# Two more tiles of edges fetched row by row by the sync engine, and edge loads issued by ScalarE, in a one-core GNN layer

### Which function is being tuned?

```python
h = relu(layernorm(x))                                 # every node
z = concat([h[dst], h[src], edge_attr_64], axis=1)     # every edge, 192 wide
signal = softplus(batchnorm(z @ W_core.T + b_core))    # mean and variance over all edges
gate = sigmoid(batchnorm(z @ W_filter.T + b_filter))
out = x + h + segment_sum(gate * signal, dst)
```

### Which lines change?

`PAIR` = 2 tiles of turn 47 (the one before the last) are no longer gathered by GpSimd. Their 256 edges and the 40 of the short column, `MOVED` = 296, are fetched by the sync engine, both sides of seven edges a turn in turns 4 to 46: it reads fourteen row numbers into registers, issues fourteen DMAs of one row each into SBUF (`moved_list`), and two turns later stores the seven to DRAM (`moved_rows`). Near the end two DMAs bring them back to SBUF in the layout of tiles (`moved_ends`). Before, a row went straight from `x` to DRAM. The loads of `edge_attr` move, but for the first four turns, from the sync engine to ScalarE, ahead of `root_nodes`. The loops of GpSimd and of the sync engine are unrolled by four more turns, the former at its end and the latter at its start.

```diff
@@ -84,11 +84,11 @@
         eng.wait_ge(semaphores[turn.j], turn.count(16 * count))
-def run_turns(eng, body, looped, turns):
-
-    for j in range(RING):
-        body(Turn(eng, 0, j))
-    with eng.Fori(1, looped // RING) as i:
+def run_turns(eng, body, looped, turns, first=RING):
+
+    for k in range(first):
+        body(Turn(eng, k // RING, k % RING))
+    with eng.Fori(first // RING, looped // RING) as i:
         known = {}
         for j in range(RING):
             body(Turn(eng, i, j, known=known))
@@ -111,6 +111,10 @@
     KEPT = (G - 1) * P
     FIRST = (G - 2) * P
     WIDTH = P + LONG
+
+    PAIR = 2
+    MOVED = PAIR * P + LONG
+    EACH = 7
     HEAD = 2
     EARLY = (TURNS - 2) * G * P
     NODE_ROWS = N // P
@@ -185,7 +189,9 @@
         node_root = sb("node_root", [P, 2, R])
         newton = sb("newton", [P, 2, R])
         ends = sb("ends", [P, RING, G, 2, D])
-        column_idx = sb("column_idx", [1, LONG, 2], I32)
+        moved_idx = sb("moved_idx", [1, MOVED, 2], I32)
+        moved_list = sb("moved_list", [RING * EACH, 2 * D])
+        moved_ends = sb("moved_ends", [P, PAIR + 1, 2 * D])
         edge = sb("edge", [P, RING, G, D])
         mean_of = sb("mean_of", [P, P])
         centre_of = sb("centre_of", [P, P])
@@ -229,7 +235,7 @@
         def banks(name, shape):
             return [ctx.enter_context(nc.psum_tensor(f"{name}{b}", shape, F32)) for b in range(2)]
-        column_rows = nc.dram_tensor("column_rows", [LONG, 2 * D], F32).ap()
+        moved_rows = nc.dram_tensor("moved_rows", [MOVED, 2 * D], F32).ap()
         y_keep = nc.dram_tensor("y_keep", [D, TURNS * G * P], F32).ap()
         turned_ps = banks("turned_ps", [P, G * P])
@@ -303,9 +309,10 @@
         h_ready = sem("h_ready")
         y_kept = sem("y_kept")
         end_gathered = sem("end_gathered")
-        column_listed = sem("column_listed")
-        column_moved = sem("column_moved")
-        column_loaded = sem("column_loaded")
+        moved_listed = sem("moved_listed")
+        moved = sems("moved")
+        moved_kept = sems("moved_kept")
+        moved_loaded = sem("moved_loaded")
         end_turned = sem("end_turned")
         end_copied = sem("end_copied")
         end_centred = sem("end_centred")
@@ -362,12 +369,18 @@
         block = ctx.enter_context(nc.Block())
         LOOPED = NODE_TURNS - 1
         LATE = TURNS - 2
-        assert LOOPED // RING * RING - RING == LONG
+        assert MOVED <= EACH * (TURNS - 2 - RING)
         CONST_LOADED = 16 * (6 + 6 + 2 + 1)
         IDX_LOADED = 16 * 2
         CONST_MADE = 12
+        def load_edges(eng, t):
+            eng.dma_start(edge[0:LONG, t.j], edge_long[:, bass.ds(t.at(G), G), :]).then_inc(edges_loaded[t.j], 16)
+            tiles = G - 1 if t.is_number(TURNS - 1) else G
+            eng.dma_start(edge[LONG:P, t.j, 0:tiles, :], edge_short[:, bass.ds(t.at(G), tiles), :]).then_inc(
+                edges_loaded[t.j], 16)
+
         def load_long(eng, k, table, loaded):
             eng.dma_start(idx[0:LONG, k, 0:END], long_rows(table)[:, 0:END]).then_inc(loaded, 16)
@@ -385,14 +398,8 @@
                     wait_turn(sp, y_ready, t.back(RING), PIECES)
                     sp.dma_start(nodes[:, t.j, 0:rows, :], x_rows[:, bass.ds(t.at(R), rows), :]).then_inc(
                         nodes_loaded[t.j], 16)
-                if t.within(TURNS):
-
-                    wait_turn(sp, edge_turned, t.back(RING))
-                    sp.dma_start(edge[0:LONG, t.j], edge_long[:, bass.ds(t.at(G), G), :]).then_inc(
-                        edges_loaded[t.j], 16)
-                    tiles = G - 1 if t.is_number(TURNS - 1) else G
-                    sp.dma_start(edge[LONG:P, t.j, 0:tiles, :],
-                                 edge_short[:, bass.ds(t.at(G), tiles), :]).then_inc(edges_loaded[t.j], 16)
+                if isinstance(t.i, int) and t.within(RING):
+                    load_edges(sp, t)
             def store(t):
                 if not t.within(NODE_TURNS):
@@ -416,27 +423,70 @@
                 sp.dma_start(kept[0:D, t.j, 0:edges], y_keep[:, bass.ds(t.at(G * P), edges)]).then_inc(
                     keep_loaded[t.j], 16)
-            def move_edge(t):
-
-                if isinstance(t.i, int):
-                    return
-                edge_at = bass.ds(t.linear(RING, RING * t.shift + t.j - RING), 1)
+            def load_rows(t):
+
+                if isinstance(t.i, int) and (t.i == 0 or not t.within(TURNS - 1)):
+                    return []
+                start = first_moved(t)
+                count = min(EACH, MOVED - start) if isinstance(start, int) else EACH
+                if count <= 0:
+                    return []
                 _, rows = nc.values_load_multi_w_load_instructions(
-                    column_idx[0:1, edge_at, :].rearrange("o e s -> o (e s)"), engines=[mybir.EngineType.SP], min_val=0,
-                    max_val=N - 1, skip_runtime_bounds_check_because="each is the row of a node")
-                for side, row in enumerate(rows):
-                    sp.dma_start(column_rows[edge_at, side * D:(side + 1) * D], x[bass.ds(row, 1), :]).then_inc(
-                        column_moved, 16)
+                    moved_idx[0:1, bass.ds(start, count), :].rearrange("o e s -> o (e s)"),
+                    engines=[mybir.EngineType.SP], min_val=0, max_val=N - 1,
+                    skip_runtime_bounds_check_because="each is the row of a node")
+                return rows
+
+            def first_moved(t):
+                return t.linear(RING * EACH, EACH * (RING * (t.shift - 1) + t.j))
+
+            def fetch(t, rows, first):
+
+                for k, row in enumerate(rows, first):
+                    at = EACH * t.j + k // 2
+                    sp.dma_start(moved_list[at:at + 1, k % 2 * D:(k % 2 + 1) * D], x[bass.ds(row, 1), :]).then_inc(
+                        moved[t.j], 16)
+
+            def keep_fetched(t):
+                if isinstance(t.i, int) and (t.i <= 0 or not t.within(TURNS - 1)):
+                    return
+                start = first_moved(t)
+                count = min(EACH, MOVED - start) if isinstance(start, int) else EACH
+                if count <= 0:
+                    return
+                sp.wait_ge(moved[t.j], t.linear(32 * EACH, 32 * (EACH * t.shift - EACH + count)))
+                sp.dma_start(moved_rows[bass.ds(start, count), :], moved_list[EACH * t.j:EACH * t.j + count, :]).then_inc(
+                    moved_kept[t.j], 16)
             def turn(t):
+                if not isinstance(t.i, int) or t.within(TURNS - 1):
+                    keep_fetched(t.back(2))
+                if not isinstance(t.i, int) or 1 < t.i and t.within(TURNS - 1):
+                    sp.wait_ge(moved_kept[t.j], t.linear(16, 16 * (t.shift - 1)))
+                rows = load_rows(t)
                 store_kept(t.back(RING))
+                fetch(t, rows[:EACH], 0)
                 store(t.back(RING))
                 loads(t)
-                move_edge(t)
+                fetch(t, rows[EACH:], EACH)
                 if t.is_number(2):
-                    sp.wait_ge(column_listed, 2 * 16)
+                    list_moved()
+                if t.is_number(3):
+                    sp.wait_ge(moved_listed, 6 * 16)
                 if t.is_number(1):
                     small_loads()
+
+            def list_moved():
+
+                pairs = slice(END - (G - 1) - PAIR, END - (G - 1))
+                for k, table in enumerate((dst, src)):
+                    listed = moved_idx[0:1, 0:PAIR * P, k].rearrange("o (p e) -> o p e", e=PAIR)
+                    sp.dma_start(listed[:, 0:LONG], long_rows(table)[:, pairs].unsqueeze(0),
+                                 allow_slow_non_contiguous=True).then_inc(moved_listed, 16)
+                    sp.dma_start(listed[:, LONG:P], short_rows(table)[:, pairs].unsqueeze(0),
+                                 allow_slow_non_contiguous=True).then_inc(moved_listed, 16)
+                    sp.dma_start(moved_idx[0:1, PAIR * P:MOVED, k], long_rows(table)[:, END:EDGE_COLS].rearrange("p o -> o p"),
+                                 allow_slow_non_contiguous=True).then_inc(moved_listed, 16)
             def small_loads():
                 sp.dma_start(rest[0:REST, 0, :], x[P * NODE_ROWS:N, :]).then_inc(rest_loaded, 16)
@@ -459,14 +509,16 @@
                 sp.dma_start(idx[0:LONG, 0, END:EDGE_COLS], long_rows(dst)[:, END:EDGE_COLS],
                              allow_slow_non_contiguous=True).then_inc(const_loaded, 16)
-                for k, table in enumerate((dst, src)):
-                    sp.dma_start(column_idx[0:1, :, k], long_rows(table)[:, END:EDGE_COLS].rearrange("p o -> o p"),
-                                 allow_slow_non_contiguous=True).then_inc(column_listed, 16)
-
-            run_turns(sp, turn, LOOPED, TURNS - 1)
-            sp.wait_ge(column_moved, 16 * 2 * LONG)
-            wait_turn(sp, turned, Turn(sp, 0, TURNS - 1).back(RING))
```

(49 more changed lines are left out.)

### What does the profiler show before the change?

How to read it: one execution, slowest core, us unless ns; L and a number is a source line. 1 busy time by engine, 2 the same in 40 slices (tenths; PEclk the granted TensorE clock), 3 DMA queues, 4 the chain that set the end, 5 groups by cost and what they waited for, 6 DMA issues and landing times. The chain is left out here.

```text
span 763.1 us, 9159 instructions
## 1 busy us (share of the span) xinstructions
PE 409.3 (54%) x1210; PEld 223.8 (29%) x1210; DVE 564.6 (74%) x1210; ACT 381.8 (50%) x884; POOL 562.7 (74%) x608
## 2 busy tenths in 40 slices
PE   1657666665666566766656766754333333333310
PEld 0323333333333233333323333443222222222200
DVE  2799888999999988889998998786445544554440
ACT  1454455545544444454555444488665566556610
POOL 7777777777777777777777777547777777777774
PEclk9985867888888877577887777965555555555555
DMA  5265555555555555555555543311111111111000
GB/s 153 65 179 161 172 171 164 169 169 173 165 168 153 159 153 161 171 170 170 170 166 168 158 149 113 102 50 63 53 52 47 53 53 50 50 53 53 28 24 13
DMA packets 51505, 89.98 MB, mean 118 GB/s; under 512 B 17380, under 2 KB 24618, under 8 KB 51492
## 3 DMA queue, kind: packets, MB, share of 16 engines
q1 hardware_dynamic: 32396, 70.64, 28.7%
q0 software_dynamic: 18896, 19.08, 10.7%
q10 hardware_dynamic: 199, 0.13, 0.1%
HBM read 51.54 MB, written 38.43 MB: 118 GB/s over the span
## 5 line engine op out<-in xcount | busy, mean ns | idle before, releaser
L539 POOL DMA_INDIRECT ends<-in_x,gather_idx x358 | 337.8, 944 | 109.1 <-issue 108.8
L596 POOL DMA_INDIRECT out<-edge,scatter_idx x156 | 151.1, 969 | 60.4 <-issue 36.0
L876 PE MATMUL var_ps<-ends_sq,mean_of 128*128 128x512 f32 x96 | 76.3, 888 | 87.7 <-ACT ends_sq L694 83.4
L702 ACT ACTIVATE node_ln<-node_var,eps 128x17 f32<-128x17 f32 x46 | 14.3, 310 | 211.0 <-DVE node_var L1110 211.0
L868 PE MATMUL centred_ps<-ends_t,centre_of 128*128 128x512 f32 x96 | 65.3, 767 | 45.4 <-ACT ends_t L659 45.3
L1144 DVE SCALAR_TENSOR_TENSOR row_ps<-node_y,row_ps 128x448 f32<-128x448 f32 x138 | 74.5, 540 | 12.2
L982 PE MATMUL turned_ps<-ident,ends_t 128*128 128x128 f32 x194 | 53.5, 430 | 44.9 <-ACT ends_t L776 39.5
L881 PE MATMUL pre_ps<-edge_t,wt_edge 128*128 128x256 f32 x192 | 75.8, 539 | 0.8 <-ACT pre L679 0.8
L1153 DVE TENSOR_TENSOR node_y<-row_ps,nodes 128x448 f32<-128x448 f32 x138 | 73.5, 532 | 3.2
L1305 DVE COPY scatter_idx<-run_idx 128x4 int32 (+1 forms) x48 | 8.3, 174 | 89.3 <-DMA out<-edge,scatter_idx 89.3
L895 PE MATMUL pre_ps<-ends_h,wt_nodes 128*128 128x512 f32 x96 | 70.0, 821 | 0.6 <-DVE ends_h L1162 0.6
(11 more groups left out here) (193 smaller groups left out, 790.5 us busy)
## 6 DMA issues: line engine op xcount, KB each, us to landing
nodes<-in_x SPq DMA_DIRECT2D x45, 544.0 KB
out<-node_y SPq DMA_DIRECT2D x45, 544.0 KB, 3.1
y_keep<-keep_t SPq DMA_DIRECT2D x48, 128.0 KB, 2.7
nodes<-y_keep SPq DMA_DIRECT2D x48, 128.0 KB, 2.6
ends<-in_x,gather_idx POOLq DMA_INDIRECT x358, 2.7
edge<-in_edge_attr SPq DMA_DIRECT2D x48, 88.0 KB
out<-edge,scatter_idx POOLq DMA_INDIRECT x195, 2.2
edge<-in_edge_attr SPq DMA_DIRECT2D x49, 40.0 KB
```

The lines of the kernel that those rows point to most:

```text
L539: pool.indirect_dma_start(out=ends[:, t.j, tile, side, :], out_offset=None, in_=x, in_offset=bass.IndirectOffsetOnAxis(ap=index, axis=0),) ...
L596: pool.indirect_dma_start(out=out, out_offset=index, in_=value[:, t.j, tile, :], in_offset=None).then_inc(scattered[t.j], 16)
L876: nc.tensor.matmul(var_ps[:], mean_of[:], ends_sq[:], start=True, stop=True).then_inc(var_done, 1)
```

### How long did it take before?

| | us |
|---|---|
| median of 3 runs | 766.98 (766.12 to 767.72) |
| profiled execution | 764.93, its span 763.1 |
| busy: VectorE | 564.6 (74%) |
| busy: GpSimd | 562.7 (74%) |
| busy: TensorE matmul | 409.3 (54%) |
| busy: ScalarE | 381.8 (50%) |
| GpSimd gathers (L539), 358 of 390 | 337.8 |
| GpSimd scatters (L596), 156 of 195 | 151.1 |

### Faster or slower?

The kernel now needs 4.4% more time.

The changed kernel takes 800.47 us (799.62 to 801.42, 4 runs) against 766.66 us: the ratio is 1.0439, with a 95% interval of 1.0426 to 1.0452. It is slower by 34 us.

What follows compares the result with a forecast made beforehand. GpSimd's gathers were taken to set the pace until about 500 us, with the sync engine's added work just fitting its free time. 767.0 less 1.0 us for the four gathers gave 766.0 us, range 762.5 to 784.

Steps and rivals of the forecast that it cites:

- What sets the pace: First stage: GpSimd's gathers, 1.24 us each, eight a turn, make 10 us turns until about 500 us; price on sync engine.
- The cost of a row fetch: Sync engine, turns 4 to 46: 0.32 us per load into SBUF plus about 0.1 register work; fourteen take 5.9 us.
- The slow case of the forecast: Row fetches into SBUF cost 0.54 us; sync engine needs 9.5 us, at most 6.9 free; total 877 us.
- The extra store: Sync engine, turns 4 to 46: one more store a turn, like the existing one of 0.51 us.
- The register read: Sync engine, each turn: reading the row numbers into registers got no term in the 6.4 us of new work.
- It fits: Sync engine's 6.4 us of new work a turn taken to fit 6.2 free, since most waits exceed the mean.
- The free time: Sync engine, each turn: 4.1 us wait for node_y plus two edge loads and two row moves given up, 6.2 us.
- How an excess becomes time: First stage: sync engine's excess counts every turn; in the slow case 43 turns each grow by about 2.6 us.
- What the four gathers are worth: End of first stage: four gathers save GpSimd 5.0 us, of which 1.0 us counts, TensorE's wait for last turn's gathers.
- ScalarE's two issues: ScalarE, each turn: it issues its two edge loads while it waits for VectorE, so they add nothing.

### Why was the prediction wrong?

The main cause of the 34 us: the sync engine, which issues the loads and stores of every turn in order, has to read fourteen row numbers from SBUF into registers each turn, and in every second turn the read starts 8 bytes past a multiple of 16 and takes 3.04 us in place of 1.33. Its turn becomes 12.0 and 10.3 us by turns, 11.1 in the mean, where GpSimd's gathers need 10.0. With the odd reads begun one edge earlier, and nothing else changed, the kernel took 765.7 us in place of 800.5; the kernel before took 765.9 in the same set of runs. With the whole list moved by 8 bytes the slow reads moved to the other turns, so it is the start address that makes them slow.

Point by point:

- **What sets the pace: right for before, and the place of the risk was named.** GpSimd's 1.24 us a gather made turns of 10 us. The forecast put the price on the sync engine's free time, and that is where it fell: its waits for node_y went from 189.2 to 6.4 us.
- **The cost of a row fetch: right in sum, partly by luck.** Forecast were fourteen fetches in 5.9 us; the trace has 2.78 + 3.10 = 5.9. One issue into SBUF took 0.23 us, less than half the 0.54 of the moves between DRAM tensors before, and the register work and gap from one to the next 0.2, more than the 0.1 set down for it. An issue sized too high (0.32) and register work sized too low cancelled. The slow case of the forecast (0.54 us a row, 877 us) didn't come.
- **The extra store: sized too high.** 0.30 us, not 0.51.
- **The register read: left out, and this is the step that failed.** The sum had the fourteen fetches and the store, 6.4 us, as all that is new. The read of row numbers had no term, which puts its growth at nothing. With two numbers it had taken 0.65 us a turn before; for fourteen it took 1.33 or 3.04, so 0.7 or 2.4 us more. The even turns (10.3 us) then go over GpSimd's 10.0 by 0.3, and the odd ones by 2. The larger part, which the start address adds in odd turns, is what made the kernel slower: with every read of a full turn between 1.1 and 1.5 us it took 765.7 us, and the forecast of 766 would have held in spite of the missing term. The Trainium skill states in "Runtime: NRT & Kernel Launch", section "Instruction fetch mechanics", that a load of registers costs about 200 ns a register, even in bulk; it says so of registers loaded from HBM, while this list lies in SBUF. The odd turns agree (3.04/14 = 0.22 us a number), the even ones don't (1.33/14 = 0.10), and there the measurement decides.
- **"It fits": wrong, with a budget set to the edge.** 6.4 us of new work were held against 6.2 free in the mean and at most 6.9, on the ground that most waits for node_y were longer than their mean of 4.1 us. They hardly were: half of them lasted 4.2 us or less. The free time was itself counted too low, by about 0.5 us: the two edge loads and two row moves that went were taken at 2.08 us, the sum of their issues, and with the gaps inside each pair they had held the queue for 1.20 + 1.36 = 2.56. This is most of the reason why the even turns are only 0.3 us over, and not 6.4 + 0.7 - 6.2 = 0.9. The range (762.5 to 784) was cut for a fetch that is a little dearer, not for a missing term. The excess counts 43 times.
- **How an excess becomes time: only in part.** The forecast would have multiplied it by the turns. The last node load came 50.7 us later but the batch norm 34.8, as about 16 us went into the lead that the loads had. That is also why the kernel with the odd reads begun an edge earlier, whose last node load is still 11.7 us late, isn't slower than the kernel before.
- **What the four gathers are worth: right as far as the runs show.** The forecast counted 1.0 us of their 5.0, because at the end of the stage TensorE waited for a gather only 1.0 us and the rest is a chain through the other engines. With only two row numbers read a turn, so that the sync engine kept up, that wait was gone and the kernel was 1.05 us faster than before (ratio 0.9990, 0.9980 to 0.9999). With all the numbers read and the odd reads begun an edge earlier it was 0.2 us faster, which the interval doesn't tell from nothing. In the changed kernel itself the gathers are worth nothing: GpSimd was through at about 500 us and then waited 39.5 us for the first messages, where it had waited 12.7.
- **ScalarE's two issues: right.** The kernel before with this part alone took 765.8 us against 765.9.

### What carries over to other kernels?

An engine that only issues DMAs has a budget like any other: add up its issues, its register reads and its address work over a turn and hold that against the turn of the engine that sets the pace; its free time is the wait that the trace shows, and an instruction that isn't a DMA (here a read of a list into registers) grows with the change too. An issue that is taken away gives back the gap beside it as well. When a program reads small groups of numbers into registers, let each group begin at a multiple of 16 bytes from the start of the tensor that holds the list, if need be by reading one pair more, and look in the trace at what the read then takes. A stage that falls behind first uses up the lead of its prefetches, so a small excess may cost nothing and a larger one costs less than excess times turns.

### What did the runs show of the hardware?

- A read from SBUF into the sync engine's registers depends on count and start. At a multiple of 16 bytes from the start of the tensor that holds the list, 4 numbers took 0.56 us, 14 took 1.33 and 16 took 1.15; starting 8 bytes off, 4 took 1.13 and 14 took 3.04. These fit a read that, from an aligned start, takes each group of four in 0.2 us ((1.15 - 0.56)/3) and leftovers at 0.2 each, and from an unaligned start takes every number at 0.2 ((3.04 - 1.13)/10). This is an estimate and the mechanism is inferred; only the effect of the start was tried by itself.
- Start and count aren't all. Two numbers took 0.65 us in the kernel before, and 1.48 with the edge loads moved to ScalarE, which put the read right behind the issue of the node load. The cause stays open.
- The Trainium skill's "DMA: Bandwidth & Descriptors", section "Latency and other measured facts", sets the floor of such a load at about 600 ns. The shortest reads here, 0.56 and 0.65 us, come near it.
- The issue of a DMA of one row of 256 bytes from DRAM took the sync engine 0.23 us into SBUF (592 of them) and 0.54 us into DRAM (80 of them). The latter also had a destination in a register, so the two differ in more than the memory.
- 592 such fetches beside the gathers and node loads, fourteen a turn, did not lengthen the kernel: with no register read of fourteen numbers begun 8 bytes off it took 765.7 us, against 765.9 before.
